# Two q/k projections per group and a subtraction of row maxima through GpSimd, a DMA transpose and a matmul, in a four-layer GNN kernel

## The chip, the cores and the metric

The kernel runs on the 8 cores of one Trainium2 chip. Each core computes 16 of the 128 graphs and exchanges nothing with the others. The metric is the device time in microseconds (us) of the slowest core. PE is TensorE, DVE VectorE, ACT ScalarE, POOL GpSimd and SP the engine that issues the DMAs.

## The reference

There are 128 graphs of 128 nodes with 128 features. Each of four layers is `x = layernorm(x + layer(x, adj))`.

```
L0: q, k, v = x Wq^T, x Wk^T, x Wv^T           (8 heads of 16)
    scores = q k^T / 4 + log(adj + 1e-6)
    out = softmax(scores) v;  out Wo^T + bo
L1: h = x; five times: m = h W[l]; agg = A^T m  (A = adj != 0)
    h = gru_cell(agg, h)                        (gates r, z, n)
L2: D^-1/2 adj D^-1/2 (x W^T + b)               (D without the diagonal)
L3: relu(((1 + eps) x + adj x) W1 + b1) W2 + b2
```

## The kernel before, in words

A core treats its 16 graphs as 4 groups (0 to 3) of G = 4 graphs, so a tile of a group is 128 partitions by W = 512 columns, one PSUM bank in float32. Eight banks are shared by everything.

The order of the work is written out: `SCHEDULE` holds one string per engine with words such as `key_rows:1.1` (step, group, number), and every engine runs its steps strictly in that order, each with its own semaphore waits. `BANKS` says for each PSUM bank which tile lives there after which; a step that takes a bank first waits until the tile before has been read (`take`). There is no planner at run time. An engine's queue is therefore in order: a step that waits holds all behind it.

The attention of a group t works on two sets r of four heads (SET = 4). The softmax is exp(score - row maximum) times (adj + 1e-6), normalised later. Since queries must be lowered by the maximum before the exponential, the scores are computed twice:

- `project` (L1220, PE): four float32 products per group, each 128x128 weights by 512 columns: queries and keys of set 0, queries and keys of set 1. The host lays the weights out so that each head of 16 rows fills the end of a block of 32 partitions (ROWS), with zeros ahead of them (`in_blocks`).
- `queries` (ACT L715) and `keys` (ACT L724 or DVE L958) copy them to SBUF, the keys with a 1 added in the first row of each block (`one_rows`, made on POOL).
- `query_rows` (PE, through `scores`, L1236): scores with the query on the partitions; four heads, each with K = 32 rows in its own block of the array and its own bank.
- `maxes` (DVE L967): four reductions over 128x512, one value per graph and query, written into the first column of a block of 32 of the zeroed tile `maxima`.
- `turn_maxima` (PE, L1176): four transposes of `maxima` into a bank, so that the maxima of a head stand in the first row of its block.
- `lower_queries` (DVE L973): qT minus that bank, 128x512. With the 1 in the keys the second product then carries -max.
- `key_rows` (PE L1236): the scores again with the key on the partitions, from the lowered queries.
- `exps` (ACT L740), `weigh` (DVE L985) and `weigh_in_place` (POOL L666) multiply by the adjacency; `attend` (PE L1269), `heads_out`, `turn_heads`, `sums_inverse`, `normalise`, `turn_attended`, `attended`, `project_out`, `add_attention`, `statistics`, `inverse_deviation` (POOL), `shifted` and `norm0` finish the layer; `turn_first` and `first_state` give the first GRU state.

The GRU then takes five steps per group: `state_high` (ACT L796) and `state_low` (POOL L671) split the state in two float16 parts, `turn_state` (SP, L549) turns them by a DMA transpose, `neighbours` (PE L1342) and 18 products of 512 columns in float16 (L1300) make the gates, `sums_low`, `gated`, `before_tanh`, `old_state`, `renew`, `new_state` (DVE L1062 to L1097) and four activations of ACT do the rest. The steps of the four groups are interleaved, and so are the attention of later groups and the first GRU steps of earlier ones. The tail (L2 and L3) ends each group, the last of them (group 3) in two halves.

SP's queue holds all loads, the 20 transposes of the state and the stores. `warm_up` (L1200) are products on a tile of ones whose result nobody reads.

Of the kernel before, what the change touches and what calls it, by code (L numbers as in the profile page):

```python
# [11 lines left out]
AX_X = mybir.AxisListType.X  # L12

# [28 lines left out]
ROWS = P // SET  # L42
BY_POOL = 2
# [5 lines left out]
        load_turned:0 load_qk_weights:0 load_qk_weights:0.1 load_attention_weights:0 load_turned:1 load_tail_weights:0  # L49
        load_group:0 load_turned:2 load_gru_weights:0 load_adj:0 load_group:1 load_group:3 load_adj:1 load_group:2  # L50
        load_turned:3 turn_state:0 load_adj:3 load_adj:2 turn_state:1 turn_state:2 turn_state:0.1 turn_state:1.1
        turn_state:2.1 turn_state:3 turn_state:0.2 turn_state:1.2 turn_state:2.2 turn_state:3.1 turn_state:0.3
        turn_state:1.3 turn_state:3.2 turn_state:2.3 turn_state:0.4 turn_state:1.4 turn_state:3.3 turn_state:2.4
        turn_state:3.4 store:0 store:1 store:2 store:3 store:3.1
    """,
    "gpsimd": """
        make_column:0 make_consts:0 make_blank:0 make_blank:0.1 make_one_rows:0 weigh_in_place:0.0 weigh_in_place:0.1
        first_residual:0 weigh_in_place:0.2 weigh_in_place:0.3 without_diagonal:0 without_diagonal:1
        weigh_in_place:1.0 weigh_in_place:1.1 make_column:1 first_residual:1 weigh_in_place:1.2 weigh_in_place:1.3
        make_column:2 inverse_deviation:0 inverse_deviation:0.4 weigh_in_place:2.0 weigh_in_place:2.1 state_low:0.0  # L60
        weigh_in_place:2.2 weigh_in_place:2.3 inverse_deviation:1 first_residual:2 inverse_deviation:1.4 make_column:3
        state_low:1.0 inverse_deviation:2 inverse_deviation:2.4 inverse_root_degree:0 weigh_in_place:3.0 state_low:2.0
        weigh_in_place:3.1 state_low:0.1 first_residual:3 inverse_root_degree:1 weigh_in_place:3.2 weigh_in_place:3.3
        state_low:1.1 without_diagonal:2 without_diagonal:3 state_low:2.1 inverse_deviation:3 inverse_deviation:3.4
        state_low:3.0 state_low:0.2 state_low:1.2 state_low:2.2 with_own_state:0 state_low:3.1 state_low:0.3
        with_own_state:1 state_low:1.3 with_own_state:2 state_low:3.2 inverse_root_degree:2 state_low:2.3
        state_low:0.4 state_low:1.4 state_low:3.3 scale_rows:0 scale_rows:1 state_low:2.4 inverse_deviation:0.1
        state_low:3.4 with_own_state:3 inverse_deviation:1.1 inverse_root_degree:3 inverse_deviation:0.2 scale_rows:2
        inverse_deviation:2.1 inverse_deviation:1.2 scale_rows:3 last_residual:0 inverse_deviation:2.2 last_residual:1
        inverse_deviation:3.1 inverse_deviation:0.3 last_norm:0 inverse_deviation:3.5 last_residual:2  # L70
        inverse_deviation:1.3 last_norm:1 inverse_deviation:3.2 inverse_deviation:2.3 last_norm:2 last_residual:3
        inverse_deviation:3.6 inverse_deviation:3.3 last_residual:3.1 inverse_deviation:3.7
# [115 lines left out]
    h:3.3 r:2.4 d2:0 agg:3.4 s2:1 d2:1 s2:2 d2:2 hs:1 hid:1 warm:0.7 warm:0.8 hid:3.3 y3:3.1  # L188
    """,
    """  # L190
    qk:0.1 s:0 st:0.2 qk:2 st:0.7 st:1 s:2.1 st:1.6 y:0.1 qk:3 st:2.2 s:3.3 h0:1 h0:1.1 st:3.2 h0:2.1 st:3.7 o:3.1
    z:0.1 h:3 z:1.2 i:2.2 r:1.3 i:1.3 i:3.2 agg:0.4 z:0.4 hT:0 z:3.3
    """,
    """
# [1279 lines left out]
```

## Time and profile before

| what | value |
|---|---|
| median of 3 runs | 205.81 us (205.71 to 206.46) |
| profiled execution, its own time | 206.18 us |
| span of its slowest core (core 4) | 204.3 us |
| spans of all cores | 202.2 to 204.3 us |
| granted TensorE clock, mean per core | 0.994 to 1.000 |
| ACT busy | 154.2 us (75%) |
| POOL busy | 99.5 us (49%) |
| DMA moved | 12.44 MB, mean 61 GB/s |

Busy time of an engine counts its instructions, not its waits. The span runs from the first to the last instruction of one core; the execution's own time has 1.9 us more around it. A group of instructions is shown by line, engine, operation, tile written, tile read, shape and count, then busy time and the mean duration of one. Matmul records overlap, so that for PE the busy time divided by the count tells more than the mean of one. A float32 product leaves two records, a float32 transpose one.

### The profile page before, as it was taken

How to read it: one execution, taken by the hardware profiler on the slowest of the kernel's cores; microseconds unless marked ns; L12 is line 12 of the kernel's file. 1: busy time of each engine (PE TensorE's matmuls, PEld its weight loads, DVE VectorE, ACT ScalarE, POOL GpSimd, SP SyncE). 2: the span in 40 equal slices, each digit the busy share in tenths (PEclk: the TensorE clock that was granted, in tenths of full speed). 3: DMA queues.
4: the chain of work that ended last, by engine and by line, in shares of the span. 5: the costliest groups of instructions: out<-in, count | busy, mean ns of one | idle time of the engine just before them, and what ended most of it. 6: DMA issues, size and time to landing. Idle time of an engine off the chain costs nothing.

```text
span 204.3 us, 4945 instructions; the slowest of 8 cores (202.2 to 204.3 us)
## 1 busy us (share of the span) xinstructions
PE 190.2 (93%) x1716; PEld 117.7 (58%) x1716; DVE 163.2 (80%) x376; ACT 154.2 (75%) x330; POOL 99.5 (49%) x126
## 2 busy tenths in 40 slices
PE   7999999999999999999999999999998799798861
PEld 2565567777777655565554454544554476676640
DVE  0279999989899898898979998999999965765231
ACT  2127487798968999789898979898869599955631
POOL 6000747572972679744324265136223742787631
PEclk9999999999999999999999999999999999999997
DMA  3739900100140233311562251425110600003110
GB/s 115 216 114 238 300 15 3 51 5 3 25 134 5 51 29 76 55 33 20 103 55 55 50 106 24 79 51 105 23 29 0 56 0 2 0 0 94 41 50 26
DMA packets 27975, 12.44 MB, mean 61 GB/s; under 512 B 21552, under 2 KB 26032, under 8 KB 27952
## 3 DMA queue, kind: packets, MB, share of 16 engines
q1 hardware_dynamic: 27952, 12.14, 27.2%
q8 instruction: 14, 0.23, 0.6%
q14 instruction: 9, 0.07, 0.1%
HBM read 5.85 MB, written 1.05 MB: 34 GB/s over the span
## 4 chain that ended last, share of the span: by engine, by line
PE 71%; DVE 7%; ACT 7%; issue 6%; DMA 4%; POOL 3%; POOLq 0%; DVEq 0%; ACTq 0%; SPq 0%
PE bank L1300 27%; PE bank L1236 9%; PE bank L1220 7%; PE bank L1176 6%; PE bank L1181 5%; DMA hn<-h 4%; PE bank L1269 4%; PE bank L1342 4%; PE bank L1388 3%; PE bank L1200 3%; ACT squares L772 2%; POOL h L671 2%; ACT w_in L691 2%; PE bank L1194 2%; PE bank L1380 2%
## 5 line engine op out<-in xcount | busy, mean ns | idle before, releaser
L1300 PE MATMUL bank<-agg,w_in 128*128 128x512 f16 x180 | 45.2, 379 | 0.0
L671 POOL TENSOR_TENSOR h<-hT,h 128x512 f16<-128x512 f32 x20 | 23.1, 1159 | 44.6 <-ACT h L796 44.4
L1300 PE MATMUL bank<-h,w_hh 128*128 128x512 f16 x180 | 44.8, 379 | 0.0
L666 POOL TENSOR_TENSOR e<-e,adj_eps 128x512 f32<-128x512 f32 x16 | 20.5, 1297 | 26.5 <-ACT adj_eps L709 16.4
L1300 PEld LDWEIGHTS bank<-h,w_hh 128*128 128x128 f16 x180 | 16.8, 98 | 17.8 <-DVE hT L1097 0.5
L1300 PEld LDWEIGHTS bank<-agg,w_in 128*128 128x128 f16 x180 | 16.5, 98 | 17.8 <-issue 2.7
L967 DVE TENSOR_REDUCE maxima<-bank 128x4 f32<-128x512 f32 x32 | 20.6, 680 | 1.9 <-PE bank L1236 1.9
L1077 DVE SCALAR_TENSOR_TENSOR bank<-bank,unscale,hn 128x512 f32<-128x512 f32 x20 | 15.1, 756 | 3.0 <-PE bank L1300 2.6
L1220 PE MATMUL bank<-xT,w_qk 128*128 128x512 f32 x32 | 16.8, 644 | 0.1
L827 ACT ACTIVATE hn<-bank,w_gru 128x512 f32<-128x512 f32 x20 | 13.6, 685 | 3.9 <-DVE bank L1077 3.7
L808 ACT ACTIVATE bank<-bank,b_half,half_unscale 128x512 f32<-128x512 f32 x20 | 14.9, 747 | 1.9 <-PE bank L1300 1.9
L614 POOL TENSOR_TENSOR rstd<-mean_square,power 128x4 f32<-128x4 f32 (+1 forms) x10 | 9.0, 897 | 14.4 <-ACT squares L772 14.4
L814 ACT ACTIVATE t_r<-bank,b_half,half_unscale 128x512 f32<-128x512 f32 x20 | 15.5, 776 | 0.4 <-PE bank L1300 0.2
L1091 DVE SCALAR_TENSOR_TENSOR bank<-bank,hn 128x512 f32<-128x512 f32 x20 | 13.9, 696 | 1.8 <-ACT hn L827 1.6
L821 ACT ACTIVATE bank<-bank,b_half,half_unscale 128x512 f32<-128x512 f32 x20 | 14.9, 744 | 0.5 <-PE bank L1300 0.4
L1062 DVE SCALAR_TENSOR_TENSOR agg<-bank,agg 128x512 f16<-128x512 f32 x20 | 13.7, 683 | 1.8 <-ACT agg L801 1.8
L1069 DVE SCALAR_TENSOR_TENSOR hn<-t_r,bank 128x512 f32<-128x512 f32 x20 | 13.6, 678 | 1.0 <-ACT t_r L814 0.8
L801 ACT ACTIVATE agg<-bank 128x512 f16<-128x512 f32 x20 | 11.9, 593 | 3.1 <-PE bank L1342 3.0
L1097 DVE SCALAR_TENSOR_TENSOR hT<-bank,kept 128x512 f32<-128x512 f32 x20 | 13.7, 687 | 0.4
L796 ACT ACTIVATE h<-hT 128x512 f16<-128x512 f32 x20 | 12.6, 629 | 1.8 <-DVE hT L1097 1.7
L1083 DVE SCALAR_TENSOR_TENSOR kept<-bank,hT 128x512 f32<-128x512 f32 x20 | 13.6, 681 | 0.4 <-ACT bank L821 0.4
L1342 PEld LDWEIGHTS bank<-adj_on,hn 128*128 128x128 f16 x160 | 10.4, 98 | 6.0 <-issue 1.8
(130 smaller groups left out, 402.6 us busy)
## 6 DMA issues: line engine op xcount, KB each, us to landing
xT<-in_x_T SPq DMA_DIRECT2D x4, 256.0 KB, 3.1
x<-in_x SPq DMA_DIRECT2D x4, 256.0 KB, 7.4
adjT<-in_adj_T SPq DMA_DIRECT2D x4, 256.0 KB, 8.5
adj<-in_adj SPq DMA_DIRECT2D x4, 256.0 KB, 6.3
out<-x SPq DMA_DIRECT2D x3, 256.0 KB, 2.6
w_tail<-in_tail SPq DMA_DIRECT2D x1, 457.5 KB, 6.1
w_gru<-in_gru SPq DMA_DIRECT2D x1, 387.0 KB, 7.0
w_l<-in_L_weight_T SPq DMA_DIRECT2D x1, 320.0 KB, 5.2
```

The costliest lines, as they stand in the source:

```text
L666: pool.tensor_tensor(ev, ev, adj_eps[t % PAIR][:], ALU.mult).then_inc(prob_sb[1].sem, 1)
L671: pool.tensor_tensor(h16[t % LANES][:, 1, cols], hT[t][:, cols], h16[t % LANES][:, 0, cols], ALU.subtract).then_inc(hlo_sb[t], 1)
L808: act.activation(half, half, ACT.Identity, scale=half_unscale[:, l:l + 1], bias=b_half[:, 2:3]).then_inc(half_sb[t].sem, 1)
L814: act.activation(t_r[t % LANES][:, cols], place("r", t, s)[:, 0:CW], ACT.Tanh, scale=half_unscale[:, l:l + 1], bias=b_half[:, 0:1]).then_i ...
L821: act.activation(gate, gate, ACT.Tanh, scale=half_unscale[:, l:l + 1], bias=b_half[:, 1:2]).then_inc(z_sb[t].sem, 1)
L967: dve.tensor_reduce(maxima[t % PAIR][:, r, :, j, 0], by_graph(place("s", t, h)[:]), AX_X, ALU.max).then_inc(max_sb.sem, 1)
L1077: dve.scalar_tensor_tensor(inner, inner, unscale[:, l:l + 1], cand[t % LANES][:, cols], ALU.mult, ALU.add).then_inc(pre_sb[t].sem, 1)
L1091: dve.scalar_tensor_tensor(gate, gate, 1.0, cand[t % LANES][:, cols], ALU.subtract, ALU.mult).then_inc(new_sb[t].sem, 1)
L1220: pe.matmul(dst[:], w_qk[r][:, which * P:(which + 1) * P], xT[t % PAIR][:], start=True, stop=True).then_inc(qk_ps.sem, 1)
L1236: ins = pe.matmul(d[:, cols], held[t % PAIR][r][rows, cols], moving[t % PAIR][r][rows, cols], start=True, stop=True)
L1300: ins = pe.matmul(dst[:, 0:CW], w(a)[:, cols], state(b), start=(start and n == 0), stop=(stop and n == 2))
L1342: ins = pe.matmul(dst[:, g * P:(g + 1) * P], hn16[t % LANES][:, a, at], adj_on[t][:, at], start=(a == 0), stop=(a == 1))
```

## The change

Nothing of what is computed changes except for rounding. The parts are:

1. `project`: two products per group instead of four, the plain Wq and Wk (no padding by the host; `w_qk` is one tile and one load of the same 128 KB). Set r is now heads r, r+2, r+4, r+6, so that a block of 32 rows holds two heads, one of each set.
2. `queries`: one copy per group instead of two. `keys`: still two, each the whole key tile times a 0/1 column `of_set[:, r]` that clears the other set's rows. `make_sets` on DVE makes `of_set` and a bfloat16 tile `minus_ones`; `make_one_rows` on POOL goes.
3. `turn_maxima` (PE) and `lower_queries` (DVE) go. In their place: `maxes` writes to `greatest`; `split_maxima` (POOL) makes three bfloat16 parts of it, 16 values a partition, four small instructions with two chained waits; `turn_parts` (SP) turns the 128x512 bfloat16 tile `parts` by a DMA transpose into `part_rows`; `lower_rows` (PE) adds four products of `minus_ones` (K = 32 rows, bfloat16) by `part_rows` (512 columns) onto the second scores, behind `key_rows`, which now leaves its accumulation open.
4. `centre_tail` in one DVE instruction fewer; the `warm_tile` has 128 columns instead of 512 and is read four times over; the number of warm-up products is the same.
5. A new order on all five queues and a new table of banks. Among it: the GRU's weights are loaded before the second group, each load of a later group stands behind a `turn_parts` on SP's queue, and more GRU steps of groups 0 to 2 stand ahead of `turn_first:3` on PE (37 gate blocks of three products, 30 before).

```diff
-        load_turned:0 load_qk_weights:0 load_qk_weights:0.1 load_attention_weights:0 load_turned:1 load_tail_weights:0
-        load_group:0 load_turned:2 load_gru_weights:0 load_adj:0 load_group:1 load_group:3 load_adj:1 load_group:2
+        load_turned:0 load_qk_weights:0 load_gru_weights:0 load_turned:1 load_group:0 load_attention_weights:0
+        load_tail_weights:0 turn_parts:0 load_group:1 load_adj:0 turn_parts:0.1 load_group:2 turn_parts:1 load_turned:2
...
-        warm_up:0 project:0.0 project:0.1 project:0.2 query_rows:0.0 project:0.3 project_values:0 warm_up:0.1
-        turn_maxima:0.0 query_rows:0.1 key_rows:0.0 project:1.0 project:1.1 project:1.2 turn_maxima:0.1 query_rows:1.0
-        project:1.3 project:2.0 project:2.1 query_rows:1.1 attend:0.0 input_product:0 key_rows:0.1 turn_maxima:1.0
+        warm_up:0 project:0 project:0.1 warm_up:0.1 input_product:0 query_rows:0 input_product:0.1 input_product:0.2
+        query_rows:0.1 project:1 project:1.1 key_rows:0 lower_rows:0 project_values:0 query_rows:1 project_values:1
+        key_rows:0.1 lower_rows:0.1 input_product:0.3 attend:0 query_rows:1.1 input_product:0.4 key_rows:1 lower_rows:1
...
+            def turn_parts(t, r):
+
+                sp.wait_ge(parts_sb.sem, parts_sb.after(t, r + 1))
+                if t >= PAIR:
+                    sp.wait_ge(st_ps.sem, st_ps.after(t - PAIR, r + 1))
+                sp.dma_start_transpose(part_rows[t % PAIR][r][:],
+                                       parts[t % PAIR][r][:].rearrange("p g j w -> p (g j w)")).then_inc(part_rows_sb[r][t].sem, 16)
...
+            def split_maxima(t, r):
+
+                top, rest, part = (a[t % PAIR][r] for a in (greatest, left_over, parts))
+                pool.wait_ge(blank_made, PAIR * SETS)
+                pool.wait_ge(max_sb.sem, max_sb.after(t, (r + 1) * SET))
+                if t >= PAIR:
+                    pool.wait_ge(part_rows_sb[r][t].sem, part_rows_sb[r][t].after(t - PAIR))
+                link(pool.tensor_copy(part[:, :, :, 0], top[:]))
+                pool.tensor_tensor(rest[:], top[:], part[:, :, :, 0], ALU.subtract)
+                link(pool.tensor_tensor(part[:, :, :, 1], top[:], part[:, :, :, 0], ALU.subtract))
+                pool.tensor_tensor(part[:, :, :, 2], rest[:], part[:, :, :, 1], ALU.subtract).then_inc(parts_sb.sem, 1)
...
-                act.activation(kT[t % PAIR][r][:], place("qk", t, 2 * r + 1)[:], ACT.Identity,
-                               bias=one_rows[:]).then_inc(k_sb[t], 1)
+                act.activation(kT[t % PAIR][r][:], place("qk", t, 1)[:], ACT.Copy,
+                               scale=of_set[:, r:r + 1]).then_inc(k_sb[t], 1)
...
-            def lower_queries(t, r):
-
-                dve.wait_ge(m_ps.sem, m_ps.after(t, r + 1))
-                dve.tensor_tensor(qT[t % PAIR][r][:], qT[t % PAIR][r][:], place("m", t, r)[:],
-                                  ALU.subtract).then_inc(lower_sb.sem, 1)
...
+            def lower_rows(t, r):
+
+                pe.wait_ge(minus_made, 1)
+                pe.wait_ge(part_rows_sb[r][t].sem, part_rows_sb[r][t].after(t))
+                for j in range(SET):
+                    ins = pe.matmul(place("st", t, r * SET + j)[:], minus_ones[block_of(j)],
+                                    part_rows[t % PAIR][r][block_of(j)].rearrange("p g n -> p (g n)"), start=False, stop=True)
+                ins.then_inc(st_ps.sem, 1)
```

## Rows read from the trace of the kernel before

**Rows 1.** The page, parts 1 and 2: totals, and 40 slices in tenths.
```profile
PE 190.2 (93%) x1716; PEld 117.7 (58%) x1716; DVE 163.2 (80%) x376; ACT 154.2 (75%) x330; POOL 99.5 (49%) x126
PE   7999999999999999999999999999998799798861
DVE  0279999989899898898979998999999965765231
```
**Rows 2.** The windows: length, busy PE, PEld, DVE, ACT, POOL, clock, DMA.
```profile
5.00:132.00 127.00, 126.10 (x1336) 77.91 (x1336) 112.89 (x247) 100.51 (x183) 61.59 (x67) 1.00 0.34 74
10.50:160.00 149.50, 147.84 (x1461) 89.68 (x1462) 138.61 (x305) 122.75 (x219) 72.78 (x79) 1.00 0.31 63
177.70:204.30 26.60, 18.85 (x112) 13.75 (x112) 10.38 (x32) 13.02 (x55) 14.80 (x19) 0.95 0.13 40
```
**Rows 3.** The chain that ended last, from 130 us: start, length, what.
```profile
130.44 1.97 PE bank L1300 x9
132.43 0.75 ACT bank L808
...
140.38 4.54 DMA hn<-h
...
157.81 4.44 DMA hn<-h
...
177.07 0.61 DVE hT L1097
```
**Rows 4.** The same chain, pieces that price a block of PE.
```profile
28.61 0.44 PE bank L1176 x4
...
31.03 1.10 PE bank L1236 x32
32.14 0.58 PE bank L1176 x4
...
35.42 0.86 PE bank L1220 x2
```
**Rows 5.** Groups of instructions by line: busy us, mean ns, idle before.
```profile
L1300 PE MATMUL bank<-agg,w_in 128*128 128x512 f16 x180 | 45.2, 379 | 0.0
L1220 PE MATMUL bank<-xT,w_qk 128*128 128x512 f32 x32 | 16.8, 644 | 0.1
L973 DVE TENSOR_TENSOR qT<-qT,bank 128x512 f32<-128x512 f32 x8 | 5.4, 678 | 0.1
L715 ACT ACTIVATE qT<-bank 128x512 f32<-128x512 f32 x8 | 4.7, 596 | 6.9 <-PE bank L1220 6.6
L1116 DVE SCALAR_TENSOR_TENSOR x<-bank,dis,x 128x128 f32<-128x128 f32 x16 | 4.6, 345 | 3.5 <-PE bank L1181 2.9 <-ACT x L757 0.5
L1124 DVE TENSOR_TENSOR x<-bank,x 128x512 f32<-128x512 f32 (+1 forms) x5 | 2.9, 583 | 7.2 <-PE bank L1388 7.2
```
**Rows 6.** The same view, GpSimd alone.
```profile
L612 POOL TENSOR_TENSOR var_eps<-mean_var,ln_eps 128x2 f32<-128x2 f32 (+1 forms) x13 | 2.6, 201 | 12.7 <-DVE mean_var L1021 12.6
L666 POOL TENSOR_TENSOR e<-e,adj_eps 128x512 f32<-128x512 f32 x16 | 20.5, 1297 | 26.5 <-ACT adj_eps L709 16.4 <-ACT e L740 10.1
```
**Rows 7.** The page, part 6: DMA issues, with median us to landing.
```profile
xT<-in_x_T SPq DMA_DIRECT2D x4, 256.0 KB, 3.1
adjT<-in_adj_T SPq DMA_DIRECT2D x4, 256.0 KB, 8.5
hn<-h SPq DMA_TRANSPOSE x20, 3.1
```
**Rows 8.** Timeline of the first set of heads, 9 to 16 us.
```profile
10.52 2.48 DVE L967 TENSOR_REDUCE maxima<-bank 128x4 f32<-128x512 f32 x4 [0.91 <-PE bank L1236]
13.77 0.69 DVE L973 TENSOR_TENSOR qT<-qT,bank 128x512 f32<-128x512 f32 x1
14.78 1.10 PE L1236 MATMUL bank<-qT,kT 32*128 32x128 f32 x32
15.93 1.09 ACT L740 ACTIVATE e<-bank 128x512 f32<-128x512 f32 x2 [2.47 <-PE bank L1236]
```

More of the change, by code:

```diff
@@ L180 @@
+        last_sums:3 last_dense:2 first_dense:3 first_dense:3.1 second_dense:3.1 last_dense:3 warm_up:0.7 last_sums:3.1
+        warm_up:0.8 first_dense:3.2 first_dense:3.3 warm_up:0.9 last_dense:3.1
     """,
@@ L396, in gnn_stack @@
         hsT = w_gru[:, 0:W]
[L399 removed]
+        wqk_loaded = sem("wqk_loaded")
         att_loaded, gru_loaded, tail_loaded = (sem(n) for n in ("att_loaded", "gru_loaded", "tail_loaded"))
@@ L598, in make_blank @@
             def make_blank(t, lane):
-                pool.memset(maxima[lane][:], 0.0).then_inc(blank_made, 1)
+                for r in range(SETS):
+                    pool.memset(parts[lane][r][:], 0.0).then_inc(blank_made, 1)
+            def split_maxima(t, r):
[8 more added lines that the diff above has]
+                pool.tensor_tensor(part[:, :, :, 2], rest[:], part[:, :, :, 1], ALU.subtract).then_inc(parts_sb.sem, 1)
             def inverse_deviation(t, i):
@@ L1240, in query_rows @@
-            def query_rows(t, i):
-                h = i * AT_ONCE
-                dst = [take("s", t, h + n) for n in range(AT_ONCE)]
-                pe.wait_ge(q_sb.sem, q_sb.after(t, h // SET + 1))
-                pe.wait_ge(k_sb[t], h // SET + 1)
-                scores(dst, t, h, qT, kT, s_ps)
-            def turn_maxima(t, r):
-                dst = take("m", t, r)
-                pe.wait_ge(max_sb.sem, max_sb.after(t, (r + 1) * SET))
-                turn(dst, lambda g: maxima[t % PAIR][:, r, g].rearrange("p j w -> p (j w)"), m_ps)
@@ L1252, in key_rows @@
-            def key_rows(t, i):
-                h = i * AT_ONCE
-                dst = [take("st", t, h + n) for n in range(AT_ONCE)]
-                pe.wait_ge(lower_sb.sem, lower_sb.after(t, h // SET + 1))
-                scores(dst, t, h, kT, qT, st_ps)
+                    for j, d in enumerate(dst):
+                        ins = pe.matmul(d[:, cols], held[block_of(j), cols], moving[block_of(j), cols],
+                                        start=not more or g == 0, stop=not more)
+                return ins
@@ new lines, in query_rows, with key_rows @@
+            def query_rows(t, r):
+                dst = [take("s", t, r * SET + j) for j in range(SET)]
+                pe.wait_ge(q_sb.sem, q_sb.after(t))
+                pe.wait_ge(k_sb[t], r + 1)
+                scores(dst, qT[t % PAIR], kT[t % PAIR][r], False).then_inc(s_ps.sem, 1)
+            def key_rows(t, r):
+                dst = [take("st", t, r * SET + j) for j in range(SET)]
+                pe.wait_ge(q_sb.sem, q_sb.after(t))
+                pe.wait_ge(k_sb[t], r + 1)
+                scores(dst, kT[t % PAIR][r], qT[t % PAIR], True)
```

396 lines of the change are left out of this document (190 added, 206 removed).

## The prediction

> **What bounds the kernel now.** I read the totals and the slices first [rows 1]: PE is busy 93% of the span, at 9 tenths in nearly every slice from the second to the thirtieth, and DVE, with 80% in all, stands at 7 to 9 tenths through the same stretch. So two engines are nearly full, and the chain of waits must say which one sets the time. The windows [rows 2] give 126.1 of 127.0 us of PE between 5 and 132 us, at the full granted clock, and 138.6 of 149.5 us (93%) of DVE between 10.5 and 160. The chain [rows 3] is PE without a break up to 132.4 us; from there it runs over ACT, DVE, POOL, two DMA transposes of the state (4.54 and 4.44 us) and PE in turn, up to the last state of group 3, whose last DVE instruction starts at 177.07. Behind it come 26.6 us of tail in which PE is busy 18.9 us and DVE 10.4 [rows 2]. Up to 132 us a microsecond less of PE work is thus worth one only as long as DVE can follow, and DVE has 7% of air.
>
> **PE, what goes.** Eight of 16 projections. The group has 32 records for 16 products and 16.8 us [rows 5], 1.05 us a product with the cold ones of the start; in the full stretch one product costs 0.86 us [rows 4]. I take 0.86: 8 x 0.86 = 6.9 us. Eight blocks of four transposes of the maxima: such a block costs 0.58 us where it follows a score block and 0.44 elsewhere [rows 4]; they mostly stand behind score blocks or ahead of them: 8 x 0.58 = 4.6 us. Together 11.5 us.
>
> The 0.14 us between the two transposes' prices [rows 4] is what a change from four row blocks to the whole array costs here. The Trainium skill (TensorEngine Tiling, Key Properties) says that changing the tiling mode drains the engine, and by that rule the new product, in row blocks directly behind the second scores, would pay no such drain; by the row alone it could pay once, 8 x 0.14 = 1.1 us of PE.
>
> **PE, what comes.** Eight `lower_rows` of four products with K = 32 and 512 columns, one pass. A full product of 512 columns in float16 takes 45.2 / 180 = 0.25 us busy [rows 5], so four one after another would cost 1.0 us, and four side by side 0.25. The score block is the same four blocks of the array: its 32 records of 128 float32 columns take 1.10 us where one record of a transpose takes 0.44 / 4 = 0.11, so 3.5 us of work run 3.2 side by side [rows 4]. I take 1.0 / 3.2 = 0.3 us; 8 x 0.3 = 2.4 us, bounds 2.0 and 8.0. PE's own balance is -11.5 + 2.4 = -9.1 us, between -3.5 and -9.5. Second scores accumulate instead of closing; their count is unchanged and I cost it at nothing (between -0.1 and +0.1 us a block, the difference of neighbouring score blocks in the trace being below that).
>
> **DVE.** Eight `lower_queries` go: 5.4 us [rows 5]. `make_sets` adds a small reduction and a memset, some 0.5 us, before the first projection has landed, where DVE sits idle (its slice stands at 0 to 2 tenths [rows 1]), so nothing; the shorter warm tile and the instruction saved in `centre_tail` are worth under 0.5 us and are also taken as nothing. The keys' scaling replaces the keys' addition one for one. In the new order, up to the last new state of group 3, exactly `add_second:2` and `add_last:0` move behind it: 4.6 / 4 = 1.15 and 2.9 / 4 = 0.7 us [rows 5], 1.9 us in all. All other DVE steps ahead of that point are the same. So DVE reaches the last state with 5.4 + 1.9 = 7.3 us less to do.
>
> **ACT** loses four query copies, 4 x 0.6 = 2.4 us [rows 5]; at 75% busy it isn't the one that decides, so nothing. **POOL** gets 32 small instructions. The nearest row is the sum of two to four columns, 0.20 us; one of 512 columns takes 1.30 [rows 6], so 16 columns come to some 0.23 us, a split to 4 x 0.23 plus two chained waits, 1.1 us; bounds 0.8 and 5.2 (four of the wide price). 8 x 1.1 = 9 us on an engine that is busy 49%.
>
> **The hand-off, the wait that is added.** Before, between the last maximum of a set and its second scores lie 0.6 us of transposes and 0.7 us of DVE: in the first set maxima end at 13.0 us, second scores start at 14.78, exponentials at 15.93 [rows 8]. After: split 1.1 us, transpose, then 0.3 us of `lower_rows`. For the transpose the row is the state's, of twice the bytes: 3.1 us to landing, 4.5 at most in the chain [rows 3, 7]; I take 3.1 (bounds 2 and 4.5, as half the bytes may land earlier and a queue behind loads later). So 4.5 us instead of 1.8 to 2.5. Queued behind `lower_rows` on PE is everything. The order puts work between: in set 0, from the first scores on, two input products (0.9), the second set's scores (1.1), two projections (1.7) and the second scores (1.1), 4.8 us against 2.6 of maxima + 1.1 + 3.1 = 6.8: PE waits about 2 us there, and the first exponentials start near 17.3 instead of 15.9. In that stretch DVE goes on with the second set's maxima at once instead of waiting 1 to 2 us for projections, so the wait hits an engine that has 9.1 us to give. For later sets DVE runs behind PE, and the cover is the DVE backlog itself. I cost the start at +0.8 us (bounds 0 and 2) and the other seven at nothing; if their cover were gone, each would cost up to 2.5 us.
>
> **The tail.** On PE `second_dense:2`, `last_sums:1` and `last_dense:0`, and on ACT some eleven steps of groups 0 to 2, move behind the last state. The tail has 7.7 us of PE and 13.6 of ACT left idle [rows 2], yet its chain passes through both, so I give +0.8 us (bounds 0 and 3).
>
> **The sum**, on the profiled execution (span 204.3, 206.2 with what lies around it): at the last state -7.3 by DVE, which is the smaller of DVE's 7.3 and PE's 9.1 + 3.8 moved; +0.8 start; +0.8 tail: -5.7, so 200.5 us. The median of the runs lies 0.4 us under the profiled execution, so I forecast 200.1 us for the median.
>
> **The rivals.**
> 1. *PE's gain is what counts.* DVE's 93% is not a limit, since it has idle bits that belong to waits for PE. Then the last state comes 9 to 12 us sooner (PE's 9.1 and part of the 3.8 moved): 206.2 - 9.9 = 196.3 us. For it: the chain is PE up to 132 us [rows 3]. Against: DVE would have to run at 97% in order, with no slice before at a full stretch of 9 [rows 1].
> 2. *The hand-off shows through, but not fully.* Loads of 512 to 768 KB are now issued directly ahead of a `turn_parts`; a load landed after 8.5 us where the queue was full and after 3.1 where it was empty [rows 7], so a transpose behind them lands up to 3 us later. Twice or three times 1.5 us: 203.3 us. [...]
> 3. *Group 3's own latency sets the end.* The chain behind 132 us goes step by step through group 3 with the transposes in it [rows 3]; if the new order only lets it wait elsewhere, the attention's gain is spent before, and little stays: 205.5 us, within the noise.
> 4. *Slower: PE waits at `lower_rows` in every set.* The place is PE's in-order queue behind the second scores; the price is the wait beyond the cover. With landing at 4.5 us and a split that waits its turn behind one wide POOL instruction (1.3 us [rows 6]) it is 4.5 + 1.3 + 1.1 + 0.3 - 2.4 = 4.8 us more than before, and with cover for half of that 2.4 us a set, 8 x 2.4 = 19 us against 9.1 saved: 206 + 10 = 216; it decides from 9.1 / 8 = 1.1 us a set. A milder form gives 208 to 212 us; I put 209. Against it: POOL is half idle, and PE has other groups' work in its queue.
> 5. *The row blocks of `lower_rows` don't run side by side.* PE then saves only 3.5 us, and PE binds: 206.2 - 3.5 - 3.8 x 0.5 + 1.6 = 202.4 us.
>
> **Chances.** Forecast 0.43, rival 1 0.20, rival 2 0.15, rival 3 0.09, rival 4 0.09, rival 5 0.04. The likeliest one's own range is 198.5 to 202. The range that holds 8 in 10 takes in rivals 1 and 2: 195.5 to 204.0. A measurement of this kernel can tell about 0.5%, 1 us, from no change: faster than 204.8 us in all of the forecast and rivals 1, 2 and 5, less a little for overruns: 0.79; within: 0.12; slower: 0.09.
>
> **What the changed profile would show.** Right: L1220's successor with 16 records and some 8 us; the new product 32 records at 2 to 3 us busy in all; no DVE group for `lower_queries`; DVE above 92% from 11 to 155 us; the last state's DVE instruction near 170 us; PE's idle time before `lower_rows` below 4 us, nearly all in the first sets; the part transposes landing in about 3 us. Wrong: idle time of PE before `lower_rows` of more than 9 us, transposes of parts that land after 5 us, or a tail behind the last state of 29 us and more.

## The result: slower by 2.5%, where 2.8% faster was forecast

The changed kernel takes 211.31 us (210.51 to 211.75, 4 runs), the kernel before beside it 205.93: a ratio of 1.0246 (95% interval 1.0221 to 1.0272). The forecast was 200.1 us (195.5 to 204.0). The chance of "slower" was 0.09. The time lies in the 208 to 212 us of the slower rival's milder form, but its mechanism (PE waiting at `lower_rows` in every set) is not what happened. In some executions, whatever the kernel, the cores of one die ran at a lower granted clock and took some per cent longer; times are medians of the others, and in e13 to e16, where cores 4 to 7 ran so throughout, only spans of cores 0 to 3 are compared.

The page of the changed kernel, its slowest core (core 2), totals and slices as in [rows 1]:

```profile
span 209.8 us, 4929 instructions; the slowest of 8 cores (205.5 to 209.8 us)
PE 186.6 (89%) x1700; PEld 115.4 (55%) x1700; DVE 163.2 (78%) x369; ACT 152.0 (72%) x326; POOL 106.8 (51%) x155
PE   7499399999789969999999999999999888799980
DVE  2249968889799967799999878999999997853221
PEclk9969859999999999999999999999999999999999
```

Among PE's 9s there are now a 3, a 6 and 7s, all in the first 16 slices (80 us), and the granted clock, never below 9 tenths there before, shows 6, 8 and 5. The windows say how much that is: columns as in [rows 2], the first three stretches answer to those rows (the third is the tail, from the last new state on), the others are 5 us each.

```profile
5.00:132.00 127.00, 115.80 (x1285) 72.44 (x1284) 105.11 (x226) 92.46 (x171) 68.12 (x96) 0.96 0.37 79
10.50:160.00 149.50, 141.29 (x1445) 85.68 (x1445) 130.83 (x276) 115.92 (x208) 79.27 (x107) 0.97 0.33 67
180.20:209.80 29.60, 22.71 (x144) 17.34 (x144) 11.29 (x37) 17.78 (x73) 17.30 (x21) 0.98 0.12 36
...
20.00:25.00 5.00, 1.92 (x40) 1.60 (x38) 4.93 (x9) 2.34 (x5) 4.18 (x4) 0.95 1.20 188
25.00:30.00 5.00, 4.82 (x45) 3.97 (x46) 4.45 (x10) 0.85 (x2) 1.78 (x5) 0.50 0.36 96
30.00:35.00 5.00, 5.00 (x92) 3.02 (x95) 2.78 (x5) 3.47 (x8) 3.73 (x3) 0.86 0.57 182
```

Up to 132 us PE is idle for 11.2 us instead of 0.9. That busy time falls by the same 10.3 us says nothing of its own, as busy and idle time fill a window of fixed length between them. What was saved shows in stretches that end with the same step, the last new state of group 3, here of the two slowest cores (before, then changed):

```profile
0.00:177.70 177.70, 171.34 (x1604) 103.96 (x1604) 152.84 (x344) 141.15 (x277) 84.70 (x108) 1.00 0.30 64
0.00:180.20 180.20, 163.91 (x1556) 98.05 (x1556) 151.95 (x332) 134.22 (x254) 89.50 (x135) 0.97 0.33 68
```

PE has 7.4 us less to do and DVE 0.9. In the medians of the eight cores DVE has 0.6 us less, 152.1 for 152.7, the last new state comes 1.7 us later (178.4 for 176.7), and the tail behind it takes 29.5 us for 26.7. Between 20 and 25 us PE is busy for 1.9 of 5 us, and behind that it runs a stretch at 0.50, the lower of its two levels (1.2 GHz). In the kernel before the same four stretches from 15 to 35 us have 4.8, 5.0, 5.0 and 5.0 us of PE at 1.00.

The waits of PE, longest first (line waited for, total us, times, longest):

```profile
PE bank L1194 <- DVE e L998: 3.3, 1, 3.3
PE bank L1207 <- DMA w_gru<-in_gru: 3.1, 1, 3.1
PE bank L1271 <- DMA part_rows<-parts: 3.0, 2, 2.0
```

L1194 is `project_values:1`, L1207 `input_product:0`, L1271 `lower_rows`. Only the third is the new hand-off. PE's timeline around the first (start, length, the idle time before in brackets):

```profile
19.66 1.16 PE L1194 MATMUL bank<-w_att,xT 128*128 128x128 f32 x8
20.74 1.17 PE L1249 MATMUL bank<-kT,qT 32*128 32x128 f32 x32
25.18 2.08 PE L1194 MATMUL bank<-w_att,xT 128*128 128x128 f32 x8 [3.26 <-DVE e L998]
27.19 2.09 PE L1249 MATMUL bank<-qT,kT 32*128 32x128 f32 x32
```

`project_values` takes 1.16 us before the hole and 2.08 behind it, the scores 1.17 and 2.09. So a hole costs its own length, and the work behind it takes up to twice as long while the clock is low. Between 10 and 132 us the longest wait of PE for another engine or a transfer is 0.3 us on each of the eight cores of the kernel before; in the changed kernel it is this one on every core, 2.7 us on seven and 3.3 on core 2. What held VectorE's `e` (`weigh:0`) back is on VectorE itself, beside GpSimd:

```profile
19.99 2.73 DVE L921 SCALAR_TENSOR_TENSOR w_tail<-tail_means,w_tail 128x256 f32<-128x256 f32 x2
...
23.34 1.20 DVE L903 TENSOR_SCALAR b_half<-b_half 128x2 f32<-128x2 f32 x1
24.45 1.27 DVE L998 SCALAR_TENSOR_TENSOR e<-adjT,bank 128x512 f32<-128x512 f32 x2
19.75 1.27 POOL L650 TENSOR_TENSOR x<-x,w_att 128x512 f32<-128x512 f32 x1
20.98 1.45 POOL L681 TENSOR_TENSOR e<-e,adj_eps 128x512 f32<-128x512 f32 x1
23.25 1.26 POOL L644 TENSOR_TENSOR adj<-adjT,eps_ident 128x512 f32<-128x512 f32 x1 [0.82 <-DVE eps_ident L910]
```

Three VectorE steps of constants, `centre_tail`, `tail_consts` and `halve_biases`, now stand together ahead of `weigh:0` and run from 18.9 to 24.5 us.

The eight cores also differ more. Over the executions of this study the median core of the kernel before has a span of 203.3 us and the slowest of the eight 204.1; of the changed kernel 207.5 and 209.6, with a median granted clock of 0.985 instead of 0.999. Of the loss in span (5.5 us) 4.2 us are thus on the typical core, and 1.3 us come because cores now fall out differently and the slowest counts. Over the 32 core records of the changed kernel 0.01 less clock goes with 1.25 us more span, loosely (correlation 0.48); by that line, an estimate, a core at clock 1.00 would have 205.4 us.

### The profile page after: what moved, and what is told of

It reads as the page before. It is cut to its first block, busy times and chain, and to the rows that moved or that the text cites. A ratio compares the mean times of both kernels' runs of the same rounds, so it can differ in the third digit from the quotient of the medians.

```text
span 209.8 us, 4929 instructions; the slowest of 8 cores (205.5 to 209.8 us)
## 1 busy us (share of the span) xinstructions
PE 186.6 (89%) x1700; PEld 115.4 (55%) x1700; DVE 163.2 (78%) x369; ACT 152.0 (72%) x326; POOL 106.8 (51%) x155
## 3 DMA queue, kind: packets, MB, share of 16 engines
q1 hardware_dynamic: 32160, 13.06, 29.6%
## 4 chain that ended last, share of the span: by engine, by line
DVE 34%; PE 31%; ACT 13%; DMA 9%; issue 9%; POOL 2%; SPq 1%; POOLq 0%; DVEq 0%; ACTq 0%
PE bank L1316 5%; PE bank L1249 5%; DVE bank L1090 4%; PE bank L1194 4%; DVE hn L1082 4%; DVE hT L1110 4%; DVE bank L1104 4%; DMA part_rows<-parts 4%; PE bank L1404 4%; DMA w_gru<-in_gru 4%; PE bank L1207 3%; DVE greatest L986 3%; DVE agg L1075 2%; PE bank L1285 2%; DVE kept L1096 2%
## 5 line engine op out<-in xcount | busy, mean ns | idle before, releaser
L1316 PE MATMUL bank<-agg,w_in 128*128 128x512 f16 x180 | 43.9, 379 | 0.3 <-DVE agg L1075 0.3
L1316 PEld LDWEIGHTS bank<-agg,w_in 128*128 128x128 f16 x180 | 17.0, 97 | 20.5 <-issue 3.3
L986 DVE TENSOR_REDUCE greatest<-bank 128x4 f32<-128x512 f32 x32 | 20.1, 681 | 6.6 <-PE bank L1249 6.6
L1082 DVE SCALAR_TENSOR_TENSOR hn<-t_r,bank 128x512 f32<-128x512 f32 x20 | 13.6, 681 | 4.0 <-ACT t_r L829 3.9
L1110 DVE SCALAR_TENSOR_TENSOR hT<-bank,kept 128x512 f32<-128x512 f32 x20 | 13.6, 685 | 0.4
L998 DVE SCALAR_TENSOR_TENSOR e<-adjT,bank 128x512 f32<-128x512 f32 x16 | 10.5, 679 | 4.1 <-ACT bank L755 3.8
L1096 DVE SCALAR_TENSOR_TENSOR kept<-bank,hT 128x512 f32<-128x512 f32 x20 | 13.6, 680 | 0.0
```

What stands on the lines that cost most here:

```text
L986: dve.tensor_reduce(greatest[t % PAIR][r][:, :, j], by_graph(place("s", t, h)[:]), AX_X, ALU.max).then_inc(max_sb.sem, 1)
L1082: dve.scalar_tensor_tensor(cand[t % LANES][:, cols], t_r[t % LANES][:, cols], 1.0, place("h", t, s)[:, 0:CW], ALU.add, ALU.mult).then_inc( ...
L1096: dve.scalar_tensor_tensor(kept[t % LANES][:, cols], place("z", t, s)[:, 0:CW], 1.0, hT[t][:, cols], ALU.add, ALU.mult).then_inc(kept_sb[t ...
L1110: dve.scalar_tensor_tensor(hT[t][:, cols], place("z", t, s)[:, 0:CW], -state_scale(l), kept[t % LANES][:, cols], ALU.mult, ALU.add).then_i ...
L1316: ins = pe.matmul(dst[:, 0:CW], w(a)[:, cols], state(b), start=(start and n == 0), stop=(stop and n == 2))
```

## The experiments

Times are medians, ratios are to the kernel before on the same chip with their 95% interval.

**The two holes of the start.** First TensorE's wait for `w_gru`:

```
e1  PE:   - warm_up:0.1 input_product:0 query_rows:0
          + warm_up:0.1 query_rows:0 input_product:0
```

> The changed kernel with the first input product behind the first scores on TensorE's queue instead of ahead of them. In the changed kernel TensorE waits 3.1 us there for the GRU's weights and the granted clock is 0.83 and then 0.73 in the two stretches behind. Theory A (the start is where the time goes: this wait and the clock that falls behind it): first scores start near 8 us instead of 10.6, the clock of 10 to 20 us is 1.0, and the end comes 3 to 5 us earlier, 206 to 208 us. Theory B (the hand-off of the maxima through GpSimd and the DMA is what costs, in every set): the wait only moves to the next place, below 1 us is gained, 210.5 to 211.5 us. Theory C (the end is set by the GRU steps' order and the tail, and the start is absorbed): 211 us.

210.36 us, 1.0216 (1.0186 to 1.0246): 0.9 us of the 3.1, and as this interval overlaps that of the changed kernel, even that is not clear of the noise. The first hole is gone and the second is unchanged (3.2 to 3.4 us on L1194). Then VectorE's order, and both edits:

```
e2  DVE:  - weight_range:0 centre_tail:0 tail_consts:0 halve_biases:0 weigh:0 weigh:0.1 maxes:1
          + weight_range:0 weigh:0 weigh:0.1 centre_tail:0 tail_consts:0 halve_biases:0 maxes:1
    POOL: with_own_state:0 moved to the other three
e4  e1 and e2
```

> The changed kernel with VectorE's centring of the tail weights and small constants (some 4.3 us there) behind the first two weighings instead of ahead of them, and GpSimd's with_own_state:0 moved behind the attention. In the changed kernel two scalar_tensor_tensor of centre_tail take 1.3 to 1.5 us each, and one tensor_scalar of two columns 1.2 us, each ending when a GpSimd instruction beside it ends; TensorE then waits 3.3 us for the bank that weigh:0 frees. Theory A (that wait and the clock of 0.73 behind it cost the end): TensorE's wait before project_values:1 is below 1 us, the clock from 20 to 30 us is above 0.9, and 2 to 4 us are gained, 207 to 209 us. Theory B (hand-off): below 1 us. Theory C (GRU order and tail): below 1 us.

> The edits of the first two runs together: first scores ahead of the first input product, and the weighings ahead of the centring of the tail weights with with_own_state:0 later. Theory A: both waits go and the clock stays at 1.0 to 90 us, so the gains add or more than add, 5 to 8 us, 203 to 206 us, at or below the kernel before. Theory B and C: below 2 us, 209.5 to 211 us.

e2 212.9 us, 1.0333 (1.0283 to 1.0382); e4 211.21, 1.0258 (1.0213 to 1.0304). The constants now hold up `maxes:1`, and PE waits 3.1 us (e2) and 3.5 (e4) for that, at `query_rows:1.1`. The hole moved; it didn't close.

**The hand-off.**

```
e3  lower_rows: - pe.wait_ge(part_rows_sb[r][t]...)   part_rows[t % PAIR][r][block_of(j)]
                + (only minus_made)                   still_rows[block_of(j)]   (zeros)
e9  e3, and no split_maxima, no turn_parts
```

> The changed kernel whose four lowering products per set read a tile of zeros instead of the turned parts, so that they wait for nothing; the split on GpSimd and the DMA transposes still run, the maxima are not subtracted. Theory B (the hand-off is the cost): 4 to 6 us are gained, 205 to 207 us, as TensorE's own waits for the parts (3.0 us seen) and those of the exponentials behind them (6.0 us of ScalarE) go. Theory A (the start's two waits and the clock): the waits for the weights and for VectorE's weighing stay, so 0.5 to 2 us, 209 to 211 us. Theory C: below 0.5 us.

> The changed kernel without split_maxima and without turn_parts: the lowering products read a tile of zeros and wait for nothing, GpSimd has 32 small instructions less (8.2 us), SP 8 transposes less, and no load stands behind a wait for maxima. The maxima are not subtracted. With the wait alone taken away the kernel came to 207.7 us. If the wait is all that the hand-off costs, this one is at 207.2 to 208. If GpSimd's time, the queue of transposes or the held loads cost as well, 205 to 207 us.

e3 207.38 us, 1.0054 (1.0014 to 1.0094), 3.9 us below the changed kernel (the expectations that follow say 3.6); e9 207.25, 1.0054 (1.0014 to 1.0094), in nine executions that spread from 204.8 to 208.7. On the slowest core, which is the metric, the wait is thus worth 3.9 us, and the 32 small GpSimd instructions and the eight transposes on SyncE's queue nothing beyond it. On the median core they are worth something: its span is 207.5 us in the changed kernel, 204.6 in e3 and 202.7 in e9, against 203.3 in the kernel before. VectorE is busy 151.8 us up to the last new state in e3 and 149.7 in e9 (medians of eight cores), so that it too has 2.1 us less to do without the split and the transposes. In e9's profile the last new state comes at 172.2 to 173.2 us, some 3.6 earlier than in the kernel before, and the tail of 29.5 us gives 2.8 of them back.

With the hand-off's cost gone the kernel is thus within 1% of the kernel before, and not 3% faster. The windows of e3's slowest core at 20 and 25 us show one reason:

```profile
20.00:25.00 5.00, 1.65 (x13) 1.53 (x8) 4.93 (x11) 0.62 (x2) 3.21 (x3) 0.75 0.90 261
25.00:30.00 5.00, 5.00 (x61) 3.14 (x64) 3.03 (x8) 2.56 (x5) 2.25 (x5) 0.57 0.16 29
```

The hole that VectorE makes is there without any hand-off (3.4 us in e3 and 2.6 in e9, on every core).

**The tail.** e5 is the changed kernel with the tail's order and banks of the kernel before (PE from `turn_last:1`, DVE from `add_gru:1`, ACT from `norm1:0.1`, POOL from `last_residual:0`).

> The changed kernel with the order of the last stretch (from turn_last:1 on TensorE, add_gru:1 on VectorE, norm1:0.1 on ScalarE, last_residual:0 on GpSimd) and the banks of its tiles taken from the kernel before. From the last new state to the end lie 27.3 us before and 30.3 after on the same core. If the new order of the tail costs these 3 us, the end comes 2 to 3.5 us earlier, 207.5 to 209.5 us, with the last new state where it was or up to 1.9 us later. If the tail is long because its work is the same and only comes later (the chain of group 3 is what it is), below 0.8 us is gained.

213.95 us, 1.0397 (1.0336 to 1.0459). The last new state came at 181.6 to 185.0 us instead of 175.9 to 180.2, 4.4 us later in the median, and the tail is 26.7 us again instead of 29.5. That PE's work of the earlier groups stands in group 3's way again is a reading of the order; what is shown is that moving it back costs more than the 2.8 us that the tail gains.

**Is saved work saved time?** Three kernels take work off the kernel before, in its own order:

```
e6  project, second set:  - w_qk[r][...], xT[t % PAIR]   + warm_tile[:, 0:P], warm_tile   (bf16, one pass)
e7  lower_queries:        - qT[t % PAIR][r][:]           + qT[t % PAIR][r][:, 0:16]
e8  both
```

The second set's projections read a constant tile, and the maxima are subtracted from 16 of 512 columns.

> The kernel before in which the second set's queries and keys are projected by one-pass bfloat16 products of a small constant tile instead of float32 ones; the order, the copies and the waits are unchanged. It leaves out those eight real projections. TensorE has 8 x 0.64 = 5.1 us less. If TensorE sets the time up to 132 us in the old order, 4 to 5 us are gained: 201 to 202 us. If VectorE and the waits between the engines set it, 0 to 1.5 us: 204.3 to 205.8.

> The kernel before in which lower_queries subtracts in 16 of 512 columns; everything else is unchanged. It leaves out the rest of the subtraction. VectorE has 8 x 0.5 = 4 us less, and the hand-off of the maxima is 0.5 us shorter in every set. If VectorE sets the time, 3 to 5 us are gained, 201 to 203 us; if TensorE sets it, below 1.5 us.

> Both edits of the kernel before: cheap second projections and short lowering, in the old order. By my prediction's sum (two engines nearly full, the smaller saving counts) this gives 4 us, 201.5 to 202.5 us. If the order, written for the old durations, is what ties the engines together, it gives 2 us or less, and a new order would be needed to cash it in.

e6 206.28 us, 1.0020 (0.9994 to 1.0046); e7 205.74, 1.0004 (0.9977 to 1.0032); e8 204.71, 0.9942 (0.9919 to 0.9965). Up to the last new state PE is busy some 4.5 us less in e8 and DVE 3.5, and the time fell by 1.2 us. The forecast's rule, the smaller of the two savings, gives 3.5. The window of e6 that answers to the first of [rows 2]:

```profile
5.00:132.00 127.00, 121.92 (x1328) 75.98 (x1334) 113.32 (x248) 100.59 (x184) 61.73 (x68) 1.00 0.34 74
```

PE is busy 4.2 us less than in [rows 2], while DVE, ACT and POOL get through the same work in the window as before. PE's 4.2 us became waits. This is the experiment that the forecast would have needed: an engine at 99% was not the bound.

**The whole start closed.** e10 is e1 with `weigh:0`, `weigh:0.1` and `maxes:1` to `1.3` ahead of `centre_tail` on DVE (`tail_consts` and `halve_biases` stay ahead of them) and POOL's `with_own_state:0` moved; e11 adds e3, e12 adds e9.

> The changed kernel with the first scores ahead of the first input product, and on VectorE the first weighings and group 1's first maxima ahead of the centring of the tail weights; GpSimd's with_own_state:0 later. The two runs that moved only one of these left a TensorE hole of 3.2 to 3.5 us between 18 and 23 us and half clock behind it. Theory A (the holes of the first 30 us reach the end): hole below 1 us, clock above 0.9, end at 207 to 209 us. If what is lost early is caught up anyway because the GRU steps' order sets the pace: 210 to 211.5 us as before.

> The edits of the run with the start closed, and lowering products that read zeros and wait for nothing (split and transposes still run). If the hand-off's wait (3.6 us) and the start are separate costs: 3 to 4 us below the run with the start closed. If the hand-off's cost was mostly the hole that it opens at the start: within 1 us of the run without the wait, 207 to 208 us, and so nothing added.

> The start closed, no split, no part transposes, no wait: what the two saved projections and the saved transposes and subtractions are worth in the new order with nothing put in their place. My prediction's sum has 7 us for it, 199 us. The old order gave 1.2 us for half of it. If the order ties the engines, 203 to 205.5 us.

e10 211.51 us, 1.0235 (1.0187 to 1.0283); e11 208.05, 1.0091 (1.0055 to 1.0127); e12 208.52, 1.0127 (1.0079 to 1.0175). The hole now ends at 27 to 29 us, again for `e`, with VectorE at the constants: up to 3.05 us in e10, 3.06 in e11 on six cores and 1.95 on two, 3.84 on all eight in e12. On the median core e12 is even 2.5 us slower than e9 (205.2 for 202.7), which has the start as it was. The theory that closing these two places closes the account fell here.

**The constants moved out of the start.** In e13 the three steps stand behind `weight_scales:0` (about 35 to 40 us), in e14 with e1's edit too, in e15 with e3's as well; e16 makes e13's move in the kernel before.

```
e13  DVE:  - weight_range:0 centre_tail:0 tail_consts:0 halve_biases:0 weigh:0
           + weight_range:0 weigh:0
           - weight_scales:0
           + weight_scales:0 tail_consts:0 halve_biases:0 centre_tail:0
     POOL: with_own_state:0 moved to the other three
```

> The changed kernel with VectorE's centre_tail, tail_consts and halve_biases (5.6 us between the first maxima and weigh:0, where three of them lie beside wide GpSimd instructions) moved behind weight_scales:0, and GpSimd's with_own_state:0 moved to the other ones. Theory S (the hole at the start is made by VectorE's constants and costs its length and a clock at half speed behind it): project_values:1 no longer waits 3.3 us, the clock from 20 to 35 us is 0.9 or more, 208 us (207 to 209). Rival O (VectorE is simply full up to 30 us, and the hole moves to the next product that needs one of its steps, as it did in e2): 210.5 to 213 us with PE waiting for greatest or e again.

> The same, and query_rows:0 ahead of input_product:0 on TensorE, which closes the other hole of the start (3.1 us for w_gru). Theory S: 207 us (206 to 208.5), only the hand-off's 3.6 us being left. Rival O: 210 us and more.

> The same as e14, and lower_rows reads a tile of zeros and waits for no transpose (the maxima are not subtracted; split and transposes still run). Theory S: both holes and the hand-off are gone, so the time falls below the kernel before: 203.5 us (202.5 to 204.5), with a granted clock of 0.99 and more on the median core. Rival O: 207 to 208 us, as in e3, because a hole opens elsewhere in the first 30 us.

> The kernel before with the same three constant steps behind weight_scales:0. Theory S: in the kernel before TensorE has no hole from 16 us on, so it gains nothing: 205.3 to 206.3 us. Rival: VectorE's 5 us at the start are worth as much in any of the two kernels, 203 to 204.5 us.

Median spans of cores 0 to 3: kernel before 203.1 us, e13 209.2, e14 206.1, e15 203.7, e16 210.2. e14 does fill the first 35 us, and opens a hole of 2.99 us at 35. e16 is the clearest result of the study: the kernel before, with nothing changed but the place of three small steps, is 7 us slower. PE, then DVE, of its core 2:

```profile
46.07 2.09 PE L1236 MATMUL bank<-kT,qT 32*128 32x128 f32 x32 [4.29 <-DVE qT L973]
...
40.90 1.19 DVE L888 TENSOR_SCALAR eps_ident<-ident,w_tail 128x128 f32<-128x128 f32 x1
42.01 0.14 DVE L879 TENSOR_SCALAR b_half<-w_gru 128x1 f32<-128x1 f32 x1
42.07 1.17 DVE L880 TENSOR_TENSOR b_half<-w_gru 128x2 f32<-128x2 f32 x1
```

4.7 us of constants ahead of `lower_queries` make a hole of 4.3 us; behind it the scores take 2.09 us instead of 1.1 [rows 4], and the last maxima end at 71.5 to 73.6 us instead of 65.4 to 66.8. Both rivals of the expectation were wrong: neither nothing nor a gain.

**The constants spread.** e17 is e1 with `halve_biases` behind `weight_scales:0`, `tail_consts` behind `new_state:0`, `centre_tail` behind `weigh:3.1` and POOL's `with_own_state:0` moved; e18 adds e3.

> The changed kernel with query_rows:0 ahead of input_product:0, and VectorE's constants out of the attention's way one by one: halve_biases behind weight_scales:0, tail_consts behind new_state:0, centre_tail behind weigh:3.1 (in e14 all three stood behind weight_scales:0 and made a hole of 3.0 us on TensorE at 35 us, with the clock at 0.85 from 40 to 50). Theory S (a hole costs its length and the slower clock behind it, wherever it is): no hole of over 1.3 us in the first 60 us, clock 1.0 on some cores and 0.99 on the median one, 205 us (204 to 206.5), so about level with the kernel before, though the hand-off is still there. Rival O (VectorE is the bound of the start and the hole moves on): 208 to 211 us.

> The same, and lower_rows reads a tile of zeros and waits for no transpose (the maxima are not subtracted; split and transposes still run). Theory S: 3 us below e17, 202 us (201 to 203.5), faster than the kernel before by 1 to 2%: what is left of the 9 us of removed work once neither the start nor the hand-off takes it. Rival: with neither hole nor hand-off it is still at 205 us and more, so that the middle or the tail of the order holds the rest.

e17 209.68 us, 1.0210 (1.0169 to 1.0251); e18 208.71, 1.0146 (1.0116 to 1.0177). The first 60 us are nearly clean (no hole over 1.4 us, last maxima at 63.2 to 65.3 us, some 2 us earlier than before), and the hole stands at 75 us, on e17's core 5 with POOL beside it:

```profile
75.23 2.53 DVE L924 SCALAR_TENSOR_TENSOR w_tail<-tail_means,w_tail 128x256 f32<-128x256 f32 x2
77.68 0.67 DVE L1085 SCALAR_TENSOR_TENSOR hn<-t_r,bank 128x512 f32<-128x512 f32 x1
74.81 2.67 POOL L684 TENSOR_TENSOR e<-e,adj_eps 128x512 f32<-128x512 f32 x2 [0.54 <-ACT e L758]
78.41 0.97 PE L1192 MATMUL bank<-ident,x 128*128 128x128 f32 x4 [3.69 <-DVE hn L1085]
```

But not on every core. `centre_tail`'s two instructions meet a wide GpSimd product on some cores and slip through ahead of it on others; this is their row (count, shortest/median/longest ns, when) on core 0 and core 6 of the same execution, and the spans of the eight:

```profile
L924 DVE SCALAR_TENSOR_TENSOR w_tail<-tail_means,w_tail x2: 418/422/426, 73.8 to 74.1; 128x256 f32<-128x256 f32 x2
...
L924 DVE SCALAR_TENSOR_TENSOR w_tail<-tail_means,w_tail x2: 1479/1485/1491, 74.3 to 75.7; 128x256 f32<-128x256 f32 x2
```
```profile
core 0: 204.4 us, clock 0.997
core 1: 204.1 us, clock 0.987
core 2: 204.0 us, clock 0.997
core 3: 204.3 us, clock 0.992
core 4: 205.3 us, clock 0.999
core 5: 208.6 us, clock 0.991
core 6: 208.1 us, clock 0.990
core 7: 206.0 us, clock 0.986
```

Cores 5, 6 and 7 are the three with the long instructions (1.1 to 1.5 us each) and a PE hole of 3.7 us; the others have 0.4 to 0.6 us and holes of 1.8 to 2.4. In e18 cores 2 and 6 alone have the short ones and the two shortest spans, 204.0 and 203.5 of 203.5 to 206.6. One program, one execution, and some 2 us by meeting or not meeting a GpSimd product are 2 to 4 us of span. None of the eight reached the kernel before's 203.3; in other executions of e17 single cores did (202.4).

The median core of e17 is at 205.1 us, 2.4 below the changed kernel's, but the slowest at 208.0: the wide spread of the cores stays. And e18's median core, 205.6 us, is not below e17's: with VectorE's hole elsewhere, the hand-off's wait that was worth 3.9 us in e3 is worth 1.0 us in the medians of the runs and nothing on the typical core. In e15 against e14 it was worth 2.4 us there. The parts don't add up; that each wait is partly cover for the next is the likely reason, and no run isolates it.

## Why the prediction was wrong

**The premise of the sum.** "Up to 132 us a microsecond less of PE work is thus worth one only as long as DVE can follow, and DVE has 7% of air": this is the first step that failed, and with it the forecast and rival 1 alike. That the chain ran through PE showed only that PE's next instruction was nearly always ready, not that less work for PE would end sooner. (It was not without a break either: at 10.5 to 13.8 us it ran over the first maxima on DVE.) PE, VectorE, ScalarE and GpSimd hand each other pieces of one attention in fixed orders, and an engine with less to do can come to wait for the next hand. e6 to e8 measured it in the unchanged order: with 4.5 us less for PE and 3.5 less for DVE the time fell by 1.2 us. At that rate the forecast's -7.3 at the last state would have been about -2.5, an estimate from e8. In the changed kernel the last new state came 1.7 us later.

**PE's items** were priced well. The projections have 16 records, and the product's four parts run side by side: rival 5 is out.

```profile
L1232 PE MATMUL bank<-xT,w_qk 128*128 128x512 f32 x16 | 8.2, 613 | 0.0
...
L1271 PE MATMUL bank<-part_rows,minus_ones x32: 371/384/629, 19.3 to 80.7; 32*128 32x512 bf16 x32
...
DMA to landing us min/median/max: 2.4/3.2/5.7
```

The four together take 0.40 us (0.3 forecast), 3.4 us in all for 2.4. The projections have 8.6 us less, the transposes' 5.0 are gone, and with the 3.4 that makes -10.2 where -9.1 was forecast. But over the whole kernel PE is busy only 3.6 us less (186.6 for 190.2). `input_product`, `project_values` and the scores, some of them at the slow clock behind the holes, take 4.6 us longer than before, a term that the sum did not have. (Groups overlap, so that these don't add up exactly.)

**DVE** is the second step that failed. "So DVE reaches the last state with 5.4 + 1.9 = 7.3 us less to do": it had 0.6 less on the median core, and over the whole kernel it is busy 163.2 us as before. The 5.4 us of `lower_queries` did go. But "all other DVE steps ahead of that point are the same" is true of the work and not of its time. Six steps take 6.6 us longer: `centre_tail` 1.8, `shifted` 1.5, `halve_biases` 1.0, `low_hidden_weights` 0.9, `make_ident16` 0.8 and `connected` 0.6. Two of them, before and after:

```profile
L937 DVE SCALAR_TENSOR_TENSOR w_hh<-w_gru,s_hh,w_hh 128x384 f16<-128x384 f32 x1 | 0.6, 607 | 0.0
L1028 DVE SCALAR_TENSOR_TENSOR shift<-mean_var,rstd 128x4 f32<-128x4 f32 x3 | 0.5, 154 | 1.5 <-POOL rstd L614 1.5
...
L957 DVE SCALAR_TENSOR_TENSOR w_hh<-w_gru,s_hh,w_hh 128x384 f16<-128x384 f32 x1 | 1.5, 1510 | 0.0
L1041 DVE SCALAR_TENSOR_TENSOR shift<-mean_var,rstd 128x4 f32<-128x4 f32 x3 | 1.3, 426 | 0.1
```

The long instructions looked at (L957, L879 at 163.3 us, L1041 at 175.4, and those of the timeline above) lie beside a wide GpSimd instruction and end at most 0.4 us behind it. VectorE's last state on the slowest core ends at 180.2 us, not at 170, and it is busy 88% from 10.5 to 160 us, not over 92%.

What was missed too was the cover. `centre_tail` stands in a worse place and beside a busy GpSimd: `weigh:0` and the second group's projections of values now have 5.6 us of it ahead, and TensorE had lost the projections and transposes that had kept it busy there. The order lists show that place; the forecast compared what stands before the last state, and not what stands ahead of each hand-over.

**The hand-off** was forecast at +0.8 us with the other seven sets at nothing and at most 2.5 us each. On the slowest core PE waits 3.0 us in two sets, the second of group 2 (1.0 at 56.9 us) and the first of group 3 (2.0 at 76.0), on the others 1.7 to 3.0 us in three or four, and the chain then runs through the transposes:

```profile
53.35 3.42 DMA part_rows<-parts
...
71.30 4.59 DMA part_rows<-parts
```

The landing of 3.2 us in the median is what was taken (3.1), the split is 0.25 + 0.23 + 0.27 + 0.27 us and their waits, 1.15 us (1.1 taken). The term that failed is the cover, 3.9 us by e3 instead of 0.8, and 4.8 on the median core with the split and the transposes (e9). Rival 2 (two or three sets, 1.5 us each) had this wait and nearly its size; it was right about the hand-off and wrong about all that it was subtracted from.

**The tail**: 29.6 us for 26.6 [rows 2], forecast +0.8, and "29 us and more" was named as a sign of a wrong forecast. PE is busy 22.7 us in it instead of 18.9: the 3.8 us moved behind the last state show at 3.0 of their 3.8. The forecast put them into the 7.7 us that PE idled, but the chain runs through PE for 13.6 us of the tail before and 20.0 of it now, and the tail grew by as much as moved in. e5 showed that they can't be had back by reordering the tail alone.

**Rival 3**, that the gain is spent before and little stays (205.5 us), had the right reading of [rows 3], at 0.09. **Rival 4** forecast slower for a wait in every set. The wait came in two to four of eight, 3.0 us at most where it had 19, and its milder form's 208 to 212 us holds the measured time by luck.

**The account**, as far as the runs carry it. On the median core the whole loss of 4.2 us is the hand-off's: 3.0 its wait (e3) and 1.9 the split and the transposes (e9), so that without it the new order ends 0.6 us ahead of the kernel before. On the slowest core, which counts, the hand-off is 3.9 us, and e3 stays 1.1 us (by its ratio) to 1.6 (by the medians) above the kernel before. In what is left, 2.8 us of tail, a VectorE hole of some 3 us with its slow clock, and VectorE's lengthened steps stand against the work that went. That such a hole costs 2 to 4 us is shown within e17 and, with 4.3 us for 7, by e16; that e3's remainder is made of just these is argued from the traces, not shown: in thirteen of the fourteen variants of the changed kernel a hole of 3 us or more stood on some or all cores somewhere between 20 and 80 us (2.6 us in e9), so none shows the changed order without one. Open, too, is why the clock of some cores falls by 0.005 and of others by 0.02 in the same kernel. The new mechanism in the old order of work was not tried.

## What to carry to other kernels

A full engine in a chain that hops over several engines is not a budget. Before counting a saving, take it away on the old kernel in its old order (a constant operand, fewer columns) and look whether the time moves: here 4.5 us of one engine's work and 3.5 of another's were worth 1.2 together. When work on an engine goes, list what it covered, above all lumps of constants on another engine in front of a hand-over, and look again at what now runs beside what, since steps with no more work than before took 6.6 us longer here. A lump of 4.7 us in the wrong place cost 7 us in a kernel that had not otherwise changed.

## What the runs showed of the hardware

**VectorE and GpSimd shut each other out.** In the changed kernel the subtraction of means takes 1.32 and 1.49 us where GpSimd runs a wide product beside it, and a scaling of two columns 1.20 us; each ends within 0.3 us of the end of the GpSimd instruction beside it. The rows of the kernel before, where GpSimd was idle beside them:

```profile
19.29 0.42 DVE L898 TENSOR_TENSOR w_tail<-w_tail,tail_means 128x256 f32<-128x256 f32 x1
...
27.40 0.17 DVE L881 TENSOR_SCALAR b_half<-b_half 128x2 f32<-128x2 f32 x1
```

The same happens in e16 (0.15 to 1.17 us on L880) and, with one and the same instruction in one execution, in e17 (0.42 and 1.48 us on L924). The Trainium skill (SBUF — State Buffer, Who interferes with whom) says that a VectorE instruction with two inputs in SBUF, or one in a two-port mode, and a GpSimd instruction that reads SBUF exclude each other, and that the second waits for the whole of the first. The trace agrees: 0.42 became 1.4 and 0.17 became 1.20. A small VectorE step of this kind thus takes in what GpSimd's wide one has left, up to 1.3 us here, and belongs where GpSimd waits. The reductions of `maxes` take 0.68 us in both kernels.

**A hole costs twice.** Behind a TensorE hole of 2.7 to 4.3 us the granted clock fell to the lower level for a stretch, on all eight cores of the changed kernel (0.50 to 0.90 in the mean from 25 to 30 us) and of e16, but not always: core 4 of e10 stayed at 1.00 behind 2.8 us. 1.1 to 1.2 us of scores became 2.09. With eight cores and the slowest counting, a wider spread goes with it, and that the clock causes it is not shown: the slowest stood 0.8 us above the median core before, and 2.1 us in the changed kernel.
